# Both rounds of step 0's probing on ScalarE, with the second guess made by VectorE between the keep passes and the flag

## The chip, the cores and the metric

The kernel runs on one core of one Trainium2 chip. The metric is the device time of one execution in microseconds. Three executions of the kernel before are shown, and one more was profiled. The engines are TensorE (PE, with PEld for its weight loads), VectorE (DVE), ScalarE (ACT), GpSimd (POOL) and SyncE (SP, which issues most of the transfers). Each works through its own instructions in order, and they hand over to one another through semaphores.

## The reference, cut to what matters

The input is a matrix `x` of 3327 rows and 256 columns and a weighted adjacency of 3327 by 3327. Row-normalised `x` goes through a relu and gives `h`. A graph network of two steps runs on `h`, and its normalised output is added to `x`. In each step three products are made. Two of them multiply the features by the adjacency, scaled once by row sums and once by column sums. The third is an attention whose rows are cut off at a probability of 0.9:

```
logits = (Xa @ W1) @ W2 @ (Xa @ W3).T
keep   = the largest entries of each row, up to the one with which the softmax sum reaches 0.9
A      = softmax(where(keep, logits, -inf))
Xa     = A @ Xa
```

Each step adds `Xf @ U1 + Xb @ U2 + Xa @ U3` to the output. The costly question is, for every row of 3327 entries, at which value the cut lies. The kernel does not sort. It looks for a threshold.

## The kernel before

**Groups and slots.** The 3327 rows are 26 tiles of 128. Two tiles (`TILES`) make a group, so there are 13 groups (`GROUPS`) in each of the two steps. The loop over groups is software-pipelined in slots. Slot `g` solves the threshold of group `g` (`solve`), makes logits and exponentials of group `g + 1` (`begin`), and multiplies out the rows of group `g - 1` (`end`). Slots run from -1 to 13. In slots 1 to 11 all three parts are there; slot 0 has no `end`, slot 12 has no `begin`. Slots 3 to 10 are a loop whose body holds two slots, so VectorE jumps back after slots 4, 6 and 8. Which set of buffers holds which group alternates (`par`).

**TensorE in a slot of step 0.** For each of the two tiles it first transposes the kept row `e` in banks of four blocks (L432), waits for ScalarE to copy each bank to SBUF (L583, tile `pt`), and multiplies the copies into `ax` (L452). This is `attend`, and it starts when `kept_ready` is raised. Behind each tile's attention come that tile's logits for the next group (L462, L463), which ScalarE copies to `e` (L603). Then come the output products of both tiles (L497, L500), and last the neighbour sums `sg` of the next group (L525), whose adjacency slabs SyncE loads through two buffers.

**ScalarE in a slot of step 0**, in this order: the bank copies and the scaled result `xs` (L595) of tile 0, the seven logit copies of tile 0, the same for tile 1, the bank and result copies of the output products (L614), then for each tile of the next group half the maximum, a sample exponential and the row's exponential (L630), and at the end the early probe rounds. A round is four passes, Relu and Sign for each of the two tiles (L648), each over a row of 3327 with an accumulated sum. There are `EARLY[step]` rounds for each group: one in step 0 and two in step 1. A round starts when VectorE has written the guess into `minus_t` and raised `aim_set`, and each of its passes raises `probed`.

**VectorE in a slot of step 0**, in this order: `graph` (from L772) finishes the neighbour sums; `early_probe` (from L826) turns ScalarE's sums into a value of the partial sum and `log_step` (to L895) makes the next guess; then `probe(1)` makes a second round itself, one pass over each tile (L843), with a `log_step` of its own. The maximum of the next group's tile 0 follows (`row_max(0)`, L797), which waits for that tile's logits. Then come `bracket`, two `collect` calls (L987, L991), `row_max(1)`, `finish` (L1171, which waits for the output product), and `window`, in which the first guess for the next group is made (`first_guess`, L804 to L818, which waits for the exponentials). A flag and a loop test follow (L974 to L981), with `further_window` as the loop's body where a row is not settled. Behind the loop come `threshold` (from L1095), the two keep passes (L1138), `portions` (to its last instruction, L1133), a second flag, a branch around `share`, and `kept_ready` (L1156).

**Step 1** has the same slots, but four probes instead of two (`PROBES`), two of them on ScalarE. There the second guess is made in `keep` behind the sharing of tile 0, where `early_probe` ends in L836, which writes `minus_t`.

**SyncE and GpSimd.** SyncE loads queries and slabs and stores results in the order of the slots. GpSimd copies the neighbour sums (L676) and then issues the accumulating transfers of the column sums. Neither is touched by the diff.

Of the kernel before, what the change touches and what calls it, by code (L numbers as in the profile page):

```python
# [50 lines left out]
P_NUC = 0.9  # L51
SAMPLE = NP // 8
PROBES = (2, 4)
EARLY = (1, 2)
FIXED = 2
COLUMNS = FIXED + max(PROBES)
SEGMENTS = 8
# [3 lines left out]
PROBE_PASSES = 2 * TILES  # L61
# [17 lines left out]
def gnn_program(nc, x, adjt, w1, w2d, w3d, u1, u2, u3, gamma, beta, ident_in, out):  # L79
# [6 lines left out]
    with ExitStack() as ctx:  # L86
# [3 lines left out]
        def sem(name):  # L90
            return ctx.enter_context(nc.semaphore(name))
# [127 lines left out]
        probed = sem("probed")  # L219
# [38 lines left out]
        def rounds(step, g):  # L258

            return (EARLY[0] * (GROUPS - 1) if step else 0) + EARLY[step] * (g - 1)  # L260

# [270 lines left out]
        def _(act):  # L532
# [9 lines left out]
            for step in range(2):  # L542
# [36 lines left out]
                def slot(g, par, end, solve, begin, step=step):  # L579
# [56 lines left out]
                    if begin and solve:  # L636

                        for p in range(EARLY[step]):
                            act.wait_ge(aim_set, rounds(step, g + 1) + p + 1)
# [61 lines left out]
        def _(dve):  # L701
# [16 lines left out]
            for step in range(2):  # L718
# [22 lines left out]
                def slot(g, par, end, solve, begin, step=step):  # L741
# [9 lines left out]
                    def together(*chains):  # L751

                        while chains:
                            chains = [c for c in chains if next(c, "end") != "end"]
                            dve.drain()  # L755
# [44 lines left out]
                    def first_guess():  # L800

                        s = 1 - par
                        z, zh, A, low = Z[s], Zh[s], T[f"A{s}"], txs[s][:, 0, :, 1]
                        dve.tensor_scalar(A[:, :], z[:, :], 1.0 - P_NUC, None, ALU.mult)  # L804
                        dve.reciprocal(T["rec"][:, :], zh[:, :])
                        dve.tensor_scalar(txs[s][:, 1, :, 0], z[:, :], P_NUC, None, ALU.mult)
                        dve.tensor_scalar(txs[s][:, 1, :, 1], z[:, :], P_NUC - 1.0, None, ALU.mult)
                        dve.tensor_scalar(low, z[:, :], (1.0 - P_NUC) / NP, None, ALU.mult)
                        yield

                        dve.tensor_tensor(T["nd"][:, :], z[:, :], T["rec"][:, :], ALU.mult)
                        yield
                        dve.scalar_tensor_tensor(T["num"][:, :], T["nd"][:, :], GUESS[step] * (SAMPLE / NP) ** 2,
                                                 T["nd"][:, :], ALU.mult, ALU.mult)
                        yield
                        dve.tensor_tensor(txs[s][:, 0, :, FIXED], T["num"][:, :], low, ALU.max)
                        yield
                        last = dve.tensor_scalar(minus_t[:, :], txs[s][:, 0, :, FIXED], -1.0, None, ALU.mult)  # L818
                        if solve:
                            last.then_inc(aim_set, 1)  # L820

                    def early_probe(s, p):

                        t, A = txs[s][:, 0, :, FIXED + p], T[f"A{s}"]

                        dve.scalar_tensor_tensor(T["v"][:, :], signs[:, :], float(N), t, ALU.add, ALU.mult)  # L826
                        dve.tensor_tensor(T["zr"][:, :], Z[s][:, :], excess[:, :], ALU.subtract)
                        yield
                        dve.scalar_tensor_tensor(T["q"][:, :], T["v"][:, :], -0.5, T["zr"][:, :], ALU.mult, ALU.add)

                        dve.tensor_scalar(t, t, STRICT, None, ALU.mult)
                        yield
                        yield from next_t(txs[s], A, p)
                        if p < EARLY[step] - 1:
                            yield
                            dve.tensor_scalar(minus_t[:, :], txs[s][:, 0, :, FIXED + p + 1], -1.0, None,  # L836
                                              ALU.mult).then_inc(aim_set, 1)

                    def probe(p, s, es):

                        tx, A = txs[s], T[f"A{s}"]
                        k = FIXED + p
                        each(lambda a: dve.scalar_tensor_tensor(  # L843
                            w[:, 0:N], es[a][:, 0:N], tx[:, 0, a, k:k + 1], es[a][:, 0:N], ALU.is_le, ALU.mult,
                            accum_out=T["q"][:, a:a + 1]))
                        together(next_t(tx, A, p))

                    def next_t(tx, A, p):

                        return log_step(tx, A, p) if step == 0 else line_step(tx, A, p)  # L850
# [121 lines left out]
                    def raise_flag(rows):  # L972

                        dve.tensor_reduce(flag[:, 0:1], rows, AX_X, ALU.max)  # L974
                        dve.drain()
                        dve.transpose(flagt[:, :], flag[:, :])
                        dve.drain()
                        for k in range(P // 32):
                            dve.tensor_copy(flagr[0:1, 32 * k:32 * (k + 1)], flagt[32 * k:32 * k + 1, :])
                        dve.drain()  # L980
                        dve.tensor_reduce(flagm[:, :], flagr[:, :], AX_X, ALU.max)  # L981
                        dve.drain()
                        return dve.value_load(flagm[0:1, 0:1], min_val=0, max_val=1)
# [151 lines left out]
                    def keep():  # L1135

                        for a in range(TILES):
                            dve.scalar_tensor_tensor(es[a][:, 0:N], es[a][:, 0:N], T["t"][:, a:a + 1], es[a][:, 0:N],  # L1138
                                                     ALU.is_ge, ALU.mult, accum_out=T["mge"][:, a:a + 1])
                        together(portions())  # L1140
                        if step == 0:
                            dve.reg_mov(more, raise_flag(T["some"][:, :]))

                        def share(a):
                            dve.tensor_scalar(w[:, 0:N], es[a][:, 0:N], T["t"][:, a:a + 1], T["gc"][:, a:a + 1],
                                              ALU.is_equal, ALU.mult)
                            dve.drain()
                            dve.tensor_tensor(es[a][:, 0:N], es[a][:, 0:N], w[:, 0:N], ALU.subtract)  # L1148
                            dve.drain()

                        if step == 0:

                            with dve.If(more):
                                for a in range(TILES):
                                    share(a)
                            dve.drain().then_inc(kept_ready, TILES)  # L1156
                        else:
                            for a in range(TILES):
                                share(a)
                                dve.drain().then_inc(kept_ready, 1)  # L1160
                                if begin and a < EARLY[step] - 1:
                                    dve.wait_ge(probed, PROBE_PASSES * (rounds(step, g + 1) + a + 1))
                                    together(early_probe(1 - par, a))
# [34 lines left out]
                    if begin and not solve:  # L1198
# [3 lines left out]
                        together(first_guess())  # L1202
                        for p in range(EARLY[step]):
                            probe(p, 1 - par, e[1 - par])
                    if solve:
# [3 lines left out]
                        if end:  # L1209
                            dve.wait_ge(probed, PROBE_PASSES * (rounds(step, g) + EARLY[step]))  # L1210
                            together(early_probe(par, EARLY[step] - 1))
# [58 lines left out]
```

## Time and profile before

| what | us |
| --- | --- |
| median of three executions | 2743.35 |
| lowest and highest of them | 2741.74 and 2744.40 |
| the profiled execution | 2743.15 |
| its span in the profile | 2741.5 |
| what lies around the span | 1.65 |

The span is counted from the first to the last instruction that the profile shows. Start times in the rows count from the start of the span. Busy time is the time in which an engine had an instruction in work. Idle time is put down to the instruction that follows it, with the engine, line or transfer that released it; "issue" is idle time for which the profile shows no releaser. The granted clock is TensorE's clock as a share of its full 2.4 GHz; its lower level is 0.5, or 1.2 GHz. In a waits view, a line is the instruction that waited, behind the arrow the one that released it.

### The profile page before, as it was taken

Reading aid. Unit: us, or ns where it says so; the run is one execution under the profiler, and the core shown is the slowest. Engines: PE = TensorE matmul, PEld = TensorE weight load, DVE = VectorE, ACT = ScalarE, POOL = GpSimd, SP = SyncE. Lnnn points to the kernel's source line nnn. Section 1 sums busy time; section 2 is a strip of 40 time slices with the busy share of each in tenths; the row PEclk is TensorE's granted clock in tenths of the full one; section 3 lists DMA queues with packets and bytes.
Section 4 is the critical chain, followed back from the end, with each engine's and each line's share of the span. In section 5 each row is a group of like instructions: output and inputs, shape, how many; then the busy total and the mean of one; then the engine's idle time right before and its main releaser. Section 6 shows DMA issues by size and latency. Waiting matters only on the chain.

```text
span 2741.5 us, 31624 instructions
## 1 busy us (share of the span) xinstructions
PE 2132.9 (78%) x8490; PEld 1462.2 (53%) x8490; DVE 2091.7 (76%) x5870; ACT 1235.8 (45%) x1632; POOL 119.7 (4%) x171
## 2 busy tenths in 40 slices
PE   2759985888898989145867999595989999899655
PEld 1547764666676777033425556263565566466344
DVE  1488787787887878842488888888898888888883
ACT  3435542455444545014334655352555654654331
POOL 1010000000000000000000000000000000000001
PEclk9979997999999999568988999797999999999877
DMA  5344443344444441003220211111112111211100
GB/s 130 109 109 104 94 96 93 81 106 104 96 103 97 115 114 50 10 2 113 78 66 1 70 38 45 49 34 44 38 35 66 38 45 56 64 30 45 38 16 20
DMA packets 94434, 181.00 MB, mean 66 GB/s; under 512 B 8832, under 2 KB 54336, under 8 KB 94272
## 3 DMA queue, kind: packets, MB, share of 16 engines
q1 hardware_dynamic: 86784, 135.07, 16.5%
q0 software_dynamic: 7488, 44.31, 8.4%
q14 instruction: 125, 1.02, 0.1%
q8 instruction: 37, 0.61, 0.1%
HBM read 158.89 MB, written 20.45 MB: 65 GB/s over the span
## 4 chain that ended last, share of the span: by engine, by line
DVE 38%; PE 33%; issue 12%; ACT 9%; DVEq 5%; DMA 2%; SPq 0%; ACTq 0%; POOL 0%; POOLq 0%
PE ax L452 17%; DVE e L1138 7%; DVE w L843 5%; PE tr L432 4%; DVE w L987 4%; DVE found L991 4%; PE sg L525 3%; ACT e L603 2%; PE lg L462 2%; DVEq L755 2%; DVE e L1148 2%; DVE negmax L797 2%; PE op L497 2%; ACT junk L648 2%; ACT e L630 2%
## 5 line engine op out<-in xcount | busy, mean ns | idle before, releaser
L525 PE MATMUL sg<-feat,slab 128*128 128x257 f32 (+1 forms) x2704 | 895.4, 489 | 46.8 <-DMA slab<-in_adjt 46.8
L525 PEld LDWEIGHTS sg<-feat,slab 128*128 128x128 f32 x2704 | 508.3, 190 | 423.6 <-issue 318.7
L648 ACT ACTIVATE junk<-e,minus_t 128x3327 bf16<-128x3327 f32 x144 | 442.2, 3071 | 263.5 <-DVE minus_t L836 224.2
L583 ACT ACTIVATE pt<-tr 128x512 f32<-128x512 f32 (+1 forms) x442 | 239.1, 558 | 695.7 <-PE tr L432 693.2
L432 PE MATMUL tr<-ident,e 128*128 128x128 f32 x1352 | 211.3, 285 | 283.9 <-DVEq L1156 170.5
L452 PE MATMUL ax<-xa,pt 128*128 128x256 f32 x1352 | 343.0, 401 | 97.8 <-ACT pt L583 97.8
L432 PEld LDWEIGHTS tr<-ident,e 128*128 128x128 f32 x1352 | 175.2, 148 | 326.3 <-DVEq L1156 126.5
L452 PE MATMUL ax<-feat,pt 128*128 128x256 f32 x1352 | 329.1, 388 | 6.5 <-ACT pt L583 6.5
L452 PEld LDWEIGHTS ax<-xa,pt 128*128 128x128 f32 x1352 | 259.7, 202 | 136.5 <-ACT pt L583 64.4
L843 DVE SCALAR_TENSOR_TENSOR w<-e,tx 128x3327 f32<-128x3327 f32 x84 | 309.6, 3686 | 9.1 <-issue 2.3
L452 PEld LDWEIGHTS ax<-feat,pt 128*128 128x128 f32 x1352 | 249.7, 194 | 42.9 <-ACT pt L583 8.7
L991 DVE MAX8 found<-w 128x8 f32<-128x416 f32 (+1 forms) x512 | 258.8, 578 | 6.2 <-issue 1.7
L603 ACT ACTIVATE e<-lg 128x512 f32<-128x512 f32 (+1 forms) x364 | 190.0, 565 | 111.1 <-PE lg L463 105.7
L987 DVE SCALAR_TENSOR_TENSOR w<-e,small 128x3327 f32<-128x3327 f32 x64 | 235.8, 3684 | 5.4
L797 DVE TENSOR_REDUCE negmax<-e 128x1 f32<-128x3327 f32 x52 | 188.2, 3618 | 52.8 <-ACT e L603 49.5
L462 PE MATMUL lg<-kt,qh 128*128 128x512 f32 (+1 forms) x364 | 168.8, 464 | 48.9 <-ACT e L603 32.4
L1138 DVE SCALAR_TENSOR_TENSOR e<-e,small 128x3327 f32<-128x3327 f32 x52 | 189.5, 3682 | 2.0
L630 ACT ACTIVATE e<-e,negmax 128x3327 f32<-128x3327 f32 x52 | 159.5, 3068 | 1.7
L462 PEld LDWEIGHTS lg<-kt,qh 128*128 128x128 f32 x364 | 69.4, 191 | 143.0 <-ACT e L603 120.4
L463 PE MATMUL lg<-kt,ql 128*128 128x512 f32 (+1 forms) x364 | 140.4, 386 | 0.0
L1148 DVE TENSOR_TENSOR e<-e,w 128x3327 f32<-128x3327 f32 x28 | 101.5, 3625 | 2.1
L691 POOL TENSOR_TENSOR fin<-fin,gb 128x256 f32<-128x256 f32 x26 | 20.0, 771 | 1604.8 <-DVE fin L1195 1604.8
(251 smaller groups left out, 1804.7 us busy)
## 6 DMA issues: line engine op xcount, KB each, us to landing
slab<-in_adjt SPq DMA_DIRECT2D x104, 448.0 KB, 3.4
xa<-in_adjt POOLq DMA_DIRECT2D x52, 832.0 KB, 8.9
slab<-in_adjt SPq DMA_DIRECT2D x104, 384.0 KB, 3.2
part_dram<-part SPq DMA_DIRECT2D x26, 256.0 KB, 4.0
part<-part_dram SPq DMA_DIRECT2D x26, 256.0 KB, 3.9
xa<-in_x SPq DMA_DIRECT2D x1, 3328.0 KB, 15.3
qh<-q_hi SPq DMA_DIRECT2D x52, 64.0 KB, 2.4
ql<-q_lo SPq DMA_DIRECT2D x52, 64.0 KB, 2.5
```

Source lines behind the costliest of these rows:

```text
L432: last = pe.transpose(tr[i][:, b * P:(b + 1) * P], s, ident[:, :])
L452: last = pe.matmul(ax[:, a * D:(a + 1) * D], pt[i][:, b * P:(b + 1) * P], values, start=j == 0, stop=j == NT - 1)
L462: pe.matmul(lg[i][:, 0:n], qh[a][:, :], kt[:, c:c + n], start=True, stop=False)
L525: last = pe.matmul(dst, slab[p % 2][:, b, :], rhs, start=j == 0, stop=j == NT - 1)
L583: act.activation(pt[i][:, 0:blocks * P], tr[i][:, 0:blocks * P], ACT.Copy).then_inc(tr_copied, 1)
L603: act.activation(es[a][:, c:c + m], lg[i][:, 0:m], ACT.Copy).then_inc(lg_copied, 1)
L648: act.activation(junk[:, 0:N], es[a][:, 0:N], fn, bias=minus_t[:, a:a + 1], accum_out=into[:, a:a + 1]).then_inc(probed, 1)
L797: dve.tensor_reduce(negmax[1 - par][:, a:a + 1], e[1 - par][a][:, 0:N], AX_X, ALU.max, negate=True).then_inc(max_ready, 1)
L843: each(lambda a: dve.scalar_tensor_tensor(w[:, 0:N], es[a][:, 0:N], tx[:, 0, a, k:k + 1], es[a][:, 0:N], ALU.is_le, ALU.mult, accum_out=T[ ...
L987: dve.scalar_tensor_tensor(w[:, 0:N], es[a][:, 0:N], T["u"][:, a:a + 1], es[a][:, 0:N], ALU.is_lt, ALU.mult, accum_out=T["W"][:, a:a + 1])
L991: dve.max(found[:, a, 8 * i:8 * (i + 1)], w[:, i * SEG:min(N, (i + 1) * SEG)])
L1138: dve.scalar_tensor_tensor(es[a][:, 0:N], es[a][:, 0:N], T["t"][:, a:a + 1], es[a][:, 0:N], ALU.is_ge, ALU.mult, accum_out=T["mge"][:, a:a ...
```

## The change

`EARLY` goes from one round in step 0 to two, so that ScalarE makes both probe rounds of step 0 at the end of a slot. In slots 0 to 11 of step 0, VectorE now makes the second guess (`early_probe(1 - par, 0)`) of the next group between `portions` and the second flag. It waits there until ScalarE's first round is through. The loop in which VectorE probed itself in step 0 becomes empty in all slots but slot -1, where both rounds of group 0 are now VectorE's. The `early_probe` at the slot's start, behind `graph`, now reads the second round.

```diff
 PROBES = (2, 4)
-EARLY = (1, 2)
+EARLY = (2, 2)
 FIXED = 2
...
                         together(portions())
                         if step == 0:
+                            if begin:
+                                dve.wait_ge(probed, PROBE_PASSES * (rounds(step, g + 1) + 1))
+                                together(early_probe(1 - par, 0))
                             dve.reg_mov(more, raise_flag(T["some"][:, :]))
```

## Rows read from the trace of the kernel before

**Rows 1.** Profile page, part 1: busy time of each engine, share of the span, instructions.

```profile
PE 2132.9 (78%) x8490; PEld 1462.2 (53%) x8490; DVE 2091.7 (76%) x5870; ACT 1235.8 (45%) x1632; POOL 119.7 (4%) x171
```

**Rows 2.** Waits, 270 to 1064 us: engine, line, releaser; us in total, times, longest.

```profile
ACT pt L583 <- PE tr L432: 266.3, 112, 35.9
...
DVE small L1095 <- issue: 30.7, 10, 5.2
...
DVE negmax L797 <- ACT e L603: 19.2, 9, 4.0
```

**Rows 3.** Timeline, slot 6: start, duration, engine, line, operation, count, idle before and releaser.

```profile
608.97 0.17 DVE L1133 RECIPROCAL small<-small 128x2 f32<-128x2 f32 x1
...
613.06 1.08 ACT L583 ACTIVATE pt<-tr 128x512 f32<-128x512 f32 x2 [5.25 <-PE tr L432]
...
632.13 3.62 DVE L797 TENSOR_REDUCE negmax<-e 128x1 f32<-128x3327 f32 x1 [2.15 <-ACT e L603]
...
667.66 0.17 DVE L804 TENSOR_SCALAR small<-Z 128x2 f32<-128x2 f32 x1 [1.15 <-ACT e L630]
```

**Rows 4.** Timeline, slot 6, VectorE: the guess from the early probe, then the later probe.

```profile
614.99 0.16 DVE L826 SCALAR_TENSOR_TENSOR small<-signs,tx 128x2 f32<-128x2 f32 x1 [0.20 <-issue]
...
618.58 3.68 DVE L843 SCALAR_TENSOR_TENSOR w<-e,tx 128x3327 f32<-128x3327 f32 x1
```

**Rows 5.** Timeline, the first and the last of 12 slot turns of step 0.

```profile
196.10 0.17 DVE L1133 RECIPROCAL small<-small 128x2 f32<-128x2 f32 x1
...
200.13 0.60 ACT L583 ACTIVATE pt<-tr 128x512 f32<-128x512 f32 x1 [6.51 <-PE tr L432]
...
1064.24 0.17 DVE L1133 RECIPROCAL small<-small 128x2 f32<-128x2 f32 x1
...
1068.17 1.09 ACT L583 ACTIVATE pt<-tr 128x512 f32<-128x512 f32 x2 [5.08 <-PE tr L432]
```

**Rows 6.** Timeline, end of slot 6 and start of slot 7.

```profile
675.66 0.16 DVE L1095 TENSOR_TENSOR small<-small 128x2 f32<-128x2 f32 x1 [4.92 <-issue]
...
681.65 0.19 ACT L648 ACTIVATION_READ_ACCUMULATOR junk<-e,minus_t 128x1 f32 x1
...
686.59 0.17 DVE L1133 RECIPROCAL small<-small 128x2 f32<-128x2 f32 x1
...
686.83 0.15 DVE L974 TENSOR_REDUCE flag<-small 128x1 int32<-128x2 f32 x1
...
689.54 0.65 PE L432 MATMUL tr<-ident,e 128*128 128x128 f32 x4 [2.93 <-DVEq L1156]
...
690.31 1.08 ACT L583 ACTIVATE pt<-tr 128x512 f32<-128x512 f32 x2 [8.47 <-PE tr L432]
```

**Rows 7.** Timeline, slot 7: the same instruction after the loop's test.

```profile
749.31 0.16 DVE L1095 TENSOR_TENSOR small<-small 128x2 f32<-128x2 f32 x1 [1.32 <-issue]
```

**Rows 8.** Timeline, step 1: the second guess and the two rounds around it on ScalarE.

```profile
1636.66 0.17 DVE L836 TENSOR_SCALAR minus_t<-tx 128x2 f32<-128x2 f32 x1
...
1649.51 1.06 ACT L583 ACTIVATE pt<-tr 128x512 f32<-128x512 f32 x2
```

**Rows 9.** Timeline, slot 1: its first-guess instruction, to set against slot 6's.

```profile
256.14 0.17 DVE L804 TENSOR_SCALAR small<-Z 128x2 f32<-128x2 f32 x1 [0.77 <-ACT e L630]
```

**Rows 10.** Windows, start of slot 1: us, busy and count by engine, granted clock, DMA, GB/s.

```profile
200.00:204.00 4.00, 4.00 (x14) 3.13 (x13) 3.00 (x18) 1.19 (x2) 2.45 (x4) 0.56 0.28 27
204.00:208.00 4.00, 4.00 (x24) 3.58 (x23) 3.38 (x4) 1.20 (x2) 0.00 (x0) 1.00 0.94 183
```

**Rows 11.** Timeline, slot 0: its wait for the neighbour sums.

```profile
132.39 0.16 DVE L772 TENSOR_SCALAR small<-sg 128x1 f32<-128x1 f32 x1 [4.14 <-PE sg L525]
```

**Rows 12.** Timeline, slot 12: the second wait for the output product.

```profile
1105.79 0.43 DVE L1171 TENSOR_TENSOR part<-part,feat 128x256 f32<-128x256 f32 x1 [1.49 <-ACT part L614]
```

**Rows 13.** Timeline, slot 12: one instruction in two turns of `further_window`.

```profile
1115.76 0.25 DVE L1057 SCALAR_TENSOR_TENSOR w<-ranked,small 128x32 f32<-128x32 f32 x1
...
1146.08 0.25 DVE L1057 SCALAR_TENSOR_TENSOR w<-ranked,small 128x32 f32<-128x32 f32 x1
```

## The prediction

> **What bounds the kernel now.** I read the page's busy times first. TensorE is busy for 78% of the span, VectorE for 76%, ScalarE for 45% [rows 1]. Shares over the whole span say nothing of step 0 alone, so I went on to the waits over slots 2 to 11, then to the timeline of single slots. In the waits the reader is to see two lines. ScalarE stands 266 us in front of its bank copies, waiting for TensorE's transposes; and VectorE waits 19.2 us in 9 of 10 slots in front of `row_max(0)`, for logits that ScalarE copies [rows 2]. So VectorE, with the two passes it still makes, usually gets to `row_max(0)` before the logits do.
>
> The timeline of slot 6 shows the loop that sets the time. I cut it at two points: the end of `portions` (L1133) and ScalarE's first bank copy of the next slot. From the first copy at 613.06, bank copies and `ax` products alternate, the logits follow, then the output products, the exponentials, and VectorE's first guess at 667.66, which waited 1.15 us for them [rows 3]. That stretch is 54.60 us. In slot 1 it is 56.01 (200.13 to 256.14) [rows 5, 9]. I measured it in slots 1 to 11, of which these are two: six lie at 54.6 to 54.85, five at 55.9 to 56.3, whatever VectorE was doing. It is a chain of TensorE and ScalarE. VectorE closes the loop with threshold, keep passes and portions, 18.9 us in slot 6. Then comes the turn: from L1133 over flag, branch and `kept_ready` to transposes and the first copy. It takes 4.03 us the first time and 3.93 the last [rows 5]; the 12 turns sum to 47.6, mean 3.97.
>
> **What is removed.** From slots 0 to 12 go the two VectorE passes of L843, 3.68 us each [rows 4]; the `log_step` behind them is moved, not saved. With gaps that is 7.5 us a slot. They lie between first copy and `row_max(0)`, beside the TensorE-ScalarE chain, and `row_max(0)` already waits there [rows 2, 3]. So their removal is worth nothing in slots 1 to 11: the wait grows by what they took. In slot -1 two such passes and their guess are added. Before, VectorE waited 4.14 us for the neighbour sums at the start of slot 0 [rows 11]. That wait goes, the round moves into it, and slot 0, which VectorE bounds, ends 4.0 us sooner. If the cover there were gone, it would be 0.
>
> **What is added in front of the flag.** The wait for the first round: ScalarE's last accumulator read of slot 6 ends at 681.84, and the flag came at 686.83, so the wait finds its value there with 5.0 us to spare [rows 6]. In slot 7 VectorE comes to L1095 3.6 us sooner, after an idle of 1.32 instead of 4.92 [rows 6, 7], which leaves 1.4 us. The wait costs 0. Queued behind it are flag, branch and `kept_ready`, and TensorE waits for the last. The guess costs what it costs behind `graph`: from its first instruction at 614.99 to the one behind it at 618.58, 3.59 us [rows 4]. With 0.24 from L1133 to the next instruction [rows 6], `minus_t` is written 0.24 + 3.59 = 3.83 us after L1133.
>
> **What ScalarE's second round costs.** This is the step that decides. ScalarE works in order, and the round stands in front of the next slot's bank copies. Step 1 already has this form: `minus_t` of the second guess starts at 1636.66, and the first copy behind the four passes at 1649.51, 12.85 us later [rows 8]. Nothing hides this. Before, ScalarE idled 5.25 to 8.47 us there [rows 3, 6], but that idle time ends with `kept_ready`; the new round can only start 3.8 us behind L1133, when nearly all of it is over. TensorE transposes two banks in the meantime and then waits, as nothing in its order may pass `attend`. The new turn is 3.83 + 12.85 = 16.68 us, which is 12.71 more than 3.97. There are 12 turns (slots 0 to 11 into 1 to 12): 12 x 12.71 = 152.5 us.
>
> That the turn passes through whole: in slots 1 to 11 the chain from the first copy to L804 starts from it. In slot 12 there are no logits, but VectorE waits 1.49 us for the output product there [rows 12], so ScalarE's copies decide again. VectorE's second use of `early_probe` ends some 5 us after the round, well before the logits.
>
> **TensorE's clock.** At the start of slot 1, after TensorE had done little, the granted clock is 0.56 (close to the lower level, 1.2 GHz), and 1.00 four us later [rows 10]; that slot's chain is the long one, 56.01 against 54.60. After the change TensorE does two banks of transposes and otherwise idles some 16 us before each slot. I take every chain as long: 1.4 us more for the six short slots and slot 12, 9.9 us. Its bounds are 0 and 9.9.
>
> **Sum.** 152.5 + 9.9 - 4.0 = 158.4 us. Against the profiled execution's own 2743.15 us (span 2741.5, 1.65 around it; 0.2 below the median of the runs) this gives 2901.5 us.
>
> **What no row shows.** VectorE's program grows in every slot, and L1095 comes after a jump whose idle time is 1.32 us in one slot of the loop's body and 4.92 in the other [rows 6, 7]. The ten such idles sum to 30.7 us [rows 2], so 17.5 over 1.32 each. Where the longer code puts that jump I can't tell. If no slot pays, the time is 17.5 us lower; if those that now pay 1.32 paid 4.92, 7 x 3.6 = 25 higher. I take no change, as equal numbers of slots can move either way. The Trainium skill ("Runtime: NRT & Kernel Launch", section "Instruction fetch mechanics") says that a taken branch to a target outside the two loaded pages of instructions waits for a fetch; the trace agrees as far as two copies of the same code differ by 3.6 us there.
>
> **Rivals.**
>
> *VectorE bounds step 0, so the move helps.* For it: 76% busy. With 7.5 us off slots 1 to 11, 82 us, it would give 2661. It decides if `row_max(0)` doesn't wait and ScalarE has 12.8 us free behind the guess. Against it: 9 waits in 10 slots [rows 2], and TensorE idles only 2.93 us at the turn [rows 6], so the loop could not shrink by 7.5. The Trainium skill ("Perfetto Trace Analysis", section "Optimizing Scalar/DVE Operations") states that where VectorE is saturated, handing work to ScalarE may make sense. By it the time would be this rival's; the row of waits disagrees in step 0. Chance 0.03.
>
> *The second round hides in ScalarE's idle time.* Then the turn stays near 4 us and the time near 2743, within 0.2% (5.5 us, about what a measurement can tell here). This needs the round to start before L1133, but the guess only follows `portions`. Chance 0.02.
>
> *Slower, but another size.* The turn grows as I say, and the jump's idle times move by more than I allow, or a slot needs one `further_window` more or less (30.3 us a turn in slot 12, 1115.76 to 1146.08 [rows 13]), since ScalarE's sums are rounded otherwise. This gives 2865 to 2945. Chance 0.15.
>
> *My forecast*, with the bounds of clock (-10) and jump (-17.5 to +25): 2874 to 2927. Chance 0.80.
>
> **How the numbers follow.** The range is 2876 to 2926. It holds my forecast's bounds but for the corners where both meet, and about half of the third rival, so a little under 2 in 10 stay outside. Faster by over 0.2%: 0.03; within: 0.02; slower: 0.95.
>
> **What would show it.** L648 runs 192 times instead of 144, L843 60 instead of 84. ScalarE's first copy comes 16.7 us after L1133 in 12 turns, right behind a pass of L648. TensorE's `ax` waits some 9 us for `pt` at each slot's start, with a granted clock near 0.5. VectorE waits for `row_max(0)` about 15 us in each of slots 1 to 11, some 165 us against 19.2. Step 1 keeps its length. It is wrong if first copies come within 8 us of L1133, if the wait in front of the flag is more than 1 us, or if the chain from first copy to L804 leaves 54 to 57 us.

## The result, and the profile after

The changed kernel takes 2917.27 us (median of four executions, 2915.96 to 2918.73). The kernel before, run beside it, takes 2743.88 us. The ratio is 1.0629, with a 95% interval of 1.0612 to 1.0646: slower by 6.3%. The profiled execution took 2916.92 us, its span is 2915.2 us, and TensorE's mean granted clock is 0.890 against 0.919 before.

The page, part 1, of the changed kernel:

```profile
PE 2161.1 (74%) x8490; PEld 1484.7 (51%) x8490; DVE 2007.8 (69%) x5882; ACT 1385.7 (48%) x1728; POOL 115.8 (4%) x171
```

Against [rows 1], VectorE lost 84 us of work and ScalarE gained 150. The time went the other way. The waits of slots 2 to 11 show why. The columns are those of [rows 2].

```profile
ACT pt L583 <- PE tr L432: 185.1, 100, 4.3
DVE negmax L797 <- ACT e L603: 167.6, 10, 17.1
ACT junk L648 <- DVE minus_t L836: 97.8, 10, 35.2
...
PE ax L452 <- ACT pt L583: 89.1, 20, 8.8
...
DVE small L826 <- ACT junk L648: 67.7, 10, 7.9
...
DVE small L1095 <- issue: 29.8, 10, 5.0
```

VectorE's wait for the logits grew from 19.2 to 167.6 us: this is where its saved work went, and more. ScalarE now waits for the second guess (L836), and TensorE for ScalarE's copies, up to 8.8 us at a time. The next rows are the timeline of slot 6, to be set against [rows 3] and [rows 6].

```profile
673.17 0.17 DVE L1133 RECIPROCAL small<-small 128x2 f32<-128x2 f32 x1
673.50 0.16 DVE L826 SCALAR_TENSOR_TENSOR small<-signs,tx 128x2 f32<-128x2 f32 x1 [0.16 <-issue]
...
677.11 0.17 DVE L836 TENSOR_SCALAR minus_t<-tx 128x2 f32<-128x2 f32 x1
...
677.39 3.07 ACT L648 ACTIVATE junk<-e,minus_t 128x3327 bf16<-128x3327 f32 x1 [5.36 <-DVE minus_t L836]
...
689.95 0.18 ACT L648 ACTIVATION_READ_ACCUMULATOR junk<-e,minus_t 128x1 f32 x1
690.04 1.06 ACT L583 ACTIVATE pt<-tr 128x512 f32<-128x512 f32 x2
690.16 0.16 DVE L826 SCALAR_TENSOR_TENSOR small<-signs,tx 128x2 f32<-128x2 f32 x1 [7.70 <-ACT junk L648]
690.67 3.78 PE L452 MATMUL ax<-feat,pt 128*128 128x256 f32 x8 [8.62 <-ACT pt L583]
...
711.29 3.62 DVE L797 TENSOR_REDUCE negmax<-e 128x1 f32<-128x3327 f32 x1 [16.63 <-ACT e L603]
...
746.81 0.17 DVE L804 TENSOR_SCALAR small<-Z 128x2 f32<-128x2 f32 x1 [1.15 <-ACT e L630]
```

The turn from L1133 to the first bank copy is 690.04 - 673.17 = 16.87 us, where it was 4.09. The guess is ready after 3.94 us, and the copy stands right behind the four passes, 12.93 us later. The stretch from there to the first guess is 746.81 - 690.04 = 56.77 us, where it was 54.60.

The clock at such a turn is in the windows at the start of slot 7, with the columns of [rows 10]:

```profile
772.00:776.00 4.00, 1.28 (x6) 0.87 (x5) 1.18 (x6) 3.97 (x3) 0.00 (x0) 0.50 0.02 4
776.00:780.00 4.00, 0.00 (x0) 0.00 (x0) 0.70 (x4) 3.97 (x3) 2.50 (x4) 0.50 0.29 25
780.00:784.00 4.00, 2.10 (x5) 1.73 (x6) 2.00 (x18) 2.34 (x4) 0.00 (x0) 0.50 0.90 180
784.00:788.00 4.00, 4.00 (x14) 3.25 (x14) 1.35 (x9) 0.60 (x1) 0.86 (x1) 0.58 1.04 213
788.00:792.00 4.00, 4.00 (x24) 3.53 (x23) 0.00 (x0) 1.19 (x2) 0.86 (x1) 1.00 1.03 208
```

TensorE idles while ScalarE makes the round, and the granted clock falls to 0.50, its lower level of 1.2 GHz. The first copy comes at 781.27; from 784 to 788 the mean clock is still 0.58, and only the window from 788 on has 1.00.

Last, where the 173.8 us between the two spans lie. Step 0 ends when VectorE sums the columns (L723), at 1242.38 before and at 1407.55 after:

```profile
1407.55 3.61 DVE L723 TENSOR_REDUCE w<-xa 128x26 f32<-128x3328 f32 x1
```

| part | before | after | difference |
| --- | --- | --- | --- |
| slot 0 ends at | 196.10 | 192.47 | -3.6 |
| 12 turns | 47.58 | 199.64 | +152.1 |
| first copy to first guess, slots 1 to 11 | 608.4 | 626.0 | +17.6 |
| first guess to the end of `portions`, slots 1 to 11 | 216.1 | 214.8 | -1.3 |
| slot 12 without its turn | 118.9 | 120.5 | +1.6 |
| from there to L723 | 55.3 | 54.1 | -1.2 |
| from L723 to the end of the span | 1499.1 | 1507.7 | +8.6 |

The last line is a surprise, since the diff changes nothing that runs in step 1. Rows of step 1 after the change:

```profile
1592.77 0.25 DVE L1098 SCALAR_TENSOR_TENSOR w<-ranked,small 128x32 f32<-128x32 f32 x1 [2.11 <-issue]
...
2069.38 0.42 DVE L786 TENSOR_TENSOR gr<-sg,feat 128x256 f32<-128x256 f32 x1 [1.82 <-issue]
...
2335.55 0.16 DVE L1095 TENSOR_TENSOR small<-small 128x2 f32<-128x2 f32 x1 [4.35 <-issue]
```

These are idles of VectorE in front of instructions that wait for nothing the profile shows. The ones at L1098 and L786 don't exist before, and L1095's was 3.55 us in its place. The page's queue of instruction transfers has 141 packets after and 125 before.

### The profile page after: what moved, and what is told of

It reads as the page before. It is cut to its first block, busy times and chain, and to the rows that moved or that the text cites. A ratio compares the mean times of both kernels' runs of the same rounds, so it can differ in the third digit from the quotient of the medians.

```text
span 2915.2 us, 31788 instructions
## 1 busy us (share of the span) xinstructions
PE 2161.1 (74%) x8490; PEld 1484.7 (51%) x8490; DVE 2007.8 (69%) x5882; ACT 1385.7 (48%) x1728; POOL 115.8 (4%) x171
## 4 chain that ended last, share of the span: by engine, by line
DVE 37%; PE 30%; issue 16%; ACT 10%; DVEq 5%; DMA 2%; ACTq 0%; SPq 0%; POOL 0%; POOLq 0%
PE ax L452 16%; DVE e L1138 7%; DVE w L843 5%; DVE w L987 4%; DVE found L991 4%; PE tr L432 4%; ACT junk L648 3%; DVEq L755 2%; ACT e L603 2%; PE lg L462 2%; DVE e L1151 2%; DVE negmax L797 2%; PE op L497 2%; PE sg L525 2%; ACT pt L583 1%
## 5 line engine op out<-in xcount | busy, mean ns | idle before, releaser
L648 ACT ACTIVATE junk<-e,minus_t 128x3327 bf16<-128x3327 f32 x192 | 589.6, 3071 | 382.5 <-DVE minus_t L836 336.9
L432 PE MATMUL tr<-ident,e 128*128 128x128 f32 x1352 | 223.7, 297 | 320.5 <-DVEq L1159 206.1
L452 PE MATMUL ax<-feat,pt 128*128 128x256 f32 x1352 | 343.8, 401 | 107.4 <-ACT pt L583 107.4
L432 PEld LDWEIGHTS tr<-ident,e 128*128 128x128 f32 x1352 | 185.6, 155 | 364.5 <-DVEq L1159 133.2
L452 PEld LDWEIGHTS ax<-feat,pt 128*128 128x128 f32 x1352 | 259.7, 202 | 148.0 <-ACT pt L583 85.6
L843 DVE SCALAR_TENSOR_TENSOR w<-e,tx 128x3327 f32<-128x3327 f32 x60 | 221.1, 3684 | 5.2
## 6 DMA issues: line engine op xcount, KB each, us to landing
xa<-in_x SPq DMA_DIRECT2D x1, 3328.0 KB, 15.8
```

Of the source, the lines that this page charges most:

```text
L432: last = pe.transpose(tr[i][:, b * P:(b + 1) * P], s, ident[:, :])
L452: last = pe.matmul(ax[:, a * D:(a + 1) * D], pt[i][:, b * P:(b + 1) * P], values, start=j == 0, stop=j == NT - 1)
L648: act.activation(junk[:, 0:N], es[a][:, 0:N], fn, bias=minus_t[:, a:a + 1], accum_out=into[:, a:a + 1]).then_inc(probed, 1)
L843: each(lambda a: dve.scalar_tensor_tensor(w[:, 0:N], es[a][:, 0:N], tx[:, 0, a, k:k + 1], es[a][:, 0:N], ALU.is_le, ALU.mult, accum_out=T[ ...
```

## The experiments

In all of them, turn means L1133 to ScalarE's first bank copy, and chain means first copy to the first guess (L804). Line numbers in rows are those of each kernel. Ratios are to the kernel before, run beside, with 95% intervals.

**1. The second guess behind the hand-over.** The changed kernel, with the guess moved behind `kept_ready`.

```diff
-                            if begin:
-                                dve.wait_ge(probed, PROBE_PASSES * (rounds(step, g + 1) + 1))
-                                together(early_probe(1 - par, 0))
                             dve.reg_mov(more, raise_flag(T["some"][:, :]))
...
                             dve.drain().then_inc(kept_ready, TILES)
+                            if begin:
+                                dve.wait_ge(probed, PROBE_PASSES * (rounds(step, g + 1) + 1))
+                                together(early_probe(1 - par, 0))
```

> The changed kernel, but VectorE raises the second flag and hands the kept rows to TensorE first, and only then makes the second guess. Theory (ScalarE's second round stands in front of the next slot's bank copies): the hand-over comes 3.8 us sooner and helps nothing, while the round starts later by the flag and the branch, about 2.7 us, so the turn grows from 16.6 to about 19.3 us in 12 turns: +32 us, about 2949 us. Rival (what costs is that the guess delays the hand-over): 12 x 3.8 = 46 us less, about 2871 us.

Measured: 2948.21 us, ratio 1.0742 [1.0724, 1.0760]. The turn is longer, 230.1 us over 12:

```profile
685.74 0.17 DVE L1133 RECIPROCAL small<-small 128x2 f32<-128x2 f32 x1
...
704.91 1.06 ACT L583 ACTIVATE pt<-tr 128x512 f32<-128x512 f32 x2
```

That is 19.17 us. So what counts is when ScalarE's round starts. Giving TensorE its work sooner is worth nothing, as TensorE soon stands before ScalarE's copies anyway.

**2. Only the guess moved.** The kernel before, with the guess in front of the flag, but the second round still made by VectorE.

```diff
+                            if begin:
+                                dve.wait_ge(probed, PROBE_PASSES * (rounds(step, g + 1) + 1))
+                                together(early_probe(1 - par, 0))
                             dve.reg_mov(more, raise_flag(T["some"][:, :]))
...
-                        if end:
+                        if end and step:
                             dve.wait_ge(probed, PROBE_PASSES * (rounds(step, g) + EARLY[step]))
```

> The kernel before with one part of the change alone: the second guess is made between the keep passes and the flag, but VectorE still makes the second round itself at the start of the next slot, as before. Theory: the guess costs what it delays the hand-over, 3.6 us in each of 12 turns, 43 us, with 0 to 10 us for TensorE's lower clock behind a longer idle time: 2786 to 2797 us; the other 120 us of the change are ScalarE's round. Rival (the wait and the guess in front of the flag are the whole cost, the round hides): about 2900 us. Rival (the hand-over isn't on the path): 2744 us.

Measured: 2791.34 us, ratio 1.0166 [1.0149, 1.0183]. The turns sum to 89.6 us, 42.0 more than before, and the chains to 8.6 more. So of 152 us in the turn, 42 come from VectorE's guess in front of the hand-over, and the other 110 from the round.

**3. Half of the round.** The changed kernel, with ScalarE making the two passes of tile 0 alone in the second round, and VectorE the one pass of tile 1 at the slot's start.

```diff
+                            half = step == 0 and p == 1
-                            for a in range(TILES):
+                            for a in range(1 if half else TILES):
...
+                            if step == 0:
+                                dve.scalar_tensor_tensor(w[:, 0:N], es[1][:, 0:N], tx[:, 0, 1, FIXED + 1:FIXED + 2], es[1][:, 0:N],
+                                                         ALU.is_le, ALU.mult, accum_out=T["sgt"][:, 1:2])
+                                dve.drain()
```

> The changed kernel, but of the second round in step 0 ScalarE makes only tile 0's two passes, and VectorE makes one pass of its own for tile 1 at the start of the next slot. Theory (ScalarE's round in front of the bank copies): two passes of 3.19 us fewer shorten each turn by 6.4 us, from 16.6 to about 10.2; VectorE's pass of 3.7 us lies in its wait for logits and costs nothing: 12 x 6.4 = 77 us less, about 2840 us, and the second half of the slots' growth stays. Rival (VectorE sets the time): one pass more of 3.8 us in 11 slots, about 2959 us.

Measured: 2812.79 us, ratio 1.0245 [1.0228, 1.0262].

```profile
720.24 0.17 DVE L1137 RECIPROCAL small<-small 128x2 f32<-128x2 f32 x1
...
730.43 1.06 ACT L583 ACTIVATE pt<-tr 128x512 f32<-128x512 f32 x2
```

The turn is 10.19 us and the twelve sum to 121.9, 77.7 less: two of ScalarE's passes a turn, 6.4 us, as the theory has it. Another 27 us went that it doesn't explain. Of these, 9.8 lie between the first guess and the end of `portions`, 6.1 in the chains and about 13 in step 1, which runs the same instructions as before. The next run shows a like gain at the first and the last of these places.

**4. VectorE's two passes put back.** The changed kernel, and VectorE makes the two passes again in the old place. Their sums are not used, so the result stays that of ScalarE's round.

```diff
+                            if step == 0:
+                                each(lambda a: dve.scalar_tensor_tensor(
+                                    w[:, 0:N], es[a][:, 0:N], tx[:, 0, a, FIXED + 1:FIXED + 2], es[a][:, 0:N], ALU.is_le, ALU.mult,
+                                    accum_out=T["sgt"][:, a:a + 1]))
                             dve.wait_ge(probed, PROBE_PASSES * (rounds(step, g) + EARLY[step]))
                             together(early_probe(par, EARLY[step] - 1))
```

> The changed kernel with VectorE's two passes of the second round put back at the place where they were, beside ScalarE's round; their sums are not used. Theory (the passes that were removed lay beside the chain of TensorE and ScalarE): VectorE waits 4.5 to 7.7 us for ScalarE's round and then some 15 us for the logits, so 7.5 us more of work in a slot changes nothing: 2917 us within 3. Rival (VectorE bounds step 0): 7.5 us in each of 11 slots, +82 us, about 2999 us.

Measured: 2891.05 us, ratio 1.0530 [1.0512, 1.0547]. Both missed. With more work on VectorE the kernel is 26 us faster.

```profile
709.70 3.62 DVE L797 TENSOR_REDUCE negmax<-e 128x1 f32<-128x3327 f32 x1 [16.31 <-ACT e L603]
...
749.62 0.16 DVE L1095 TENSOR_TENSOR small<-small 128x2 f32<-128x2 f32 x1 [1.32 <-issue]
```

The passes cost nothing, as `row_max(0)` still waits 11.5 to 17 us in each slot. So the step "their removal is worth nothing" holds. But L1095 in slot 6 now follows an idle of 1.32 us, where the changed kernel has 3.96 to 4.96 in the even slots. Slots 4, 6, 8 and 10 got 3 to 4 us shorter, and step 1 got 13 us shorter with nothing changed in it. What differs for step 1 is that VectorE's program is 24 instructions longer ahead of it. That became a theory of its own, tested in 7 and 8.

**5. No second round at all.** The kernel before, with one probe instead of two in step 0. It leaves out the second probe; the loop of further windows then settles what is open.

```diff
-PROBES = (2, 4)
+PROBES = (1, 4)
```

> The kernel before with the second round of step 0 left out altogether (no passes, no second guess; the loop of further windows still settles every row). Only the removal of VectorE's work is tried, with nothing put on ScalarE. Theory (that work was hidden beside the chain of TensorE and ScalarE): slots 1 to 11 without a further window keep their 73.6 to 77.9 us; slot 0, which VectorE bounds, gets some 8 us shorter; each further window more costs 30 us: about 2735 us plus 30 for each. Rival (VectorE bounds step 0): each of those slots loses 7.5 to 11.7 us, about 2620 to 2660 us plus 30 for each window more.

Measured: 3085.51 us, ratio 1.1247 [1.1222, 1.1271], with 15 further windows in step 0 instead of 3. Twelve more at about 30 us each make 3095 us by the theory and 2980 to 3020 by the rival. Two successive slots with one further window each:

```profile
671.41 0.17 DVE L1133 RECIPROCAL small<-small 128x2 f32<-128x2 f32 x1
...
696.66 3.62 DVE L797 TENSOR_REDUCE negmax<-e 128x1 f32<-128x3327 f32 x1 [11.22 <-ACT e L603]
...
777.45 0.17 DVE L1133 RECIPROCAL small<-small 128x2 f32<-128x2 f32 x1
```

Such a slot takes 106.04 us. In the kernel before, slot 3, which has one window too, takes 105.71 with both passes in it. So 7.4 us of VectorE's work, taken away with nothing added, gained nothing.

**6. The same trade in step 1.** The kernel before, with one round of step 1 on ScalarE instead of two; VectorE makes the other probes.

```diff
-EARLY = (1, 2)
+EARLY = (1, 1)
```

> The kernel before with one round on ScalarE in step 1 too, so that VectorE makes the second of the four there: the reverse of the change, in the other step. Theory (such a round helps where VectorE sets the time and hurts where TensorE and ScalarE do; in step 1 VectorE is busy for about 86% of a slot and TensorE waits): two VectorE passes more, 7.5 us in each of 12 slots, less the 1 us that VectorE waits there for ScalarE: about +79 us, 2822 us. Rival (a round in front of the bank copies costs its length in step 1 too): 12 x 12.85 us come back against 90 us, 2680 us.

Measured: 2816.16 us, ratio 1.0266 [1.0237, 1.0294]. Step 1 is 74.4 us longer. One window over step 1, first of this kernel and then of the one before (after the length come busy time and count of PE, PEld, DVE, ACT and POOL, then the clock):

```profile
1242.00:2811.00 1569.00, 1211.72 (x4320) 751.65 (x4320) 1280.13 (x3072) 560.08 (x802) 57.63 (x78) 0.89 0.15 45
```

```profile
1242.00:2737.00 1495.00, 1211.79 (x4320) 752.43 (x4320) 1194.31 (x3084) 707.80 (x899) 57.55 (x78) 0.92 0.15 47
```

VectorE's work grows by 85.8 us and the step by 74. In step 1 VectorE sets the time, and a round on ScalarE pays there. In step 0 it costs. The change copies a good trade into the stage where its premise is missing.

**7. Only the place of step 1's code.** The changed kernel, with 229 instructions behind a branch that is always taken, ahead of VectorE's step 1. They never run.

```diff
+                    dve.reg_mov(more, 0)
+                    with dve.If(more):
+                        for _ in range(229):
+                            dve.drain()
                     for i in range(2):
                         dve.wait_ge(cols_added[i], 16 * NT)
```

> The changed kernel with a branch over 229 instructions on VectorE, never run, put ahead of step 1, which moves VectorE's code of step 1 by 232 places, to 256 behind where it stood in the kernel before (the change moved it by 24). Theory (step 1 took 8.5 us more because its code lies otherwise in the pages in which instructions are fetched): step 1, from the column sums to the end, goes back from 1507.7 to 1499 us, with up to 5 us for the branch: 2909 to 2914 us. Rival (step 1 is longer for another reason): step 1 stays at 1507 or more, 2917 to 2922 us.

Measured: 2902.98 us, ratio 1.0585 [1.0561, 1.0608]. Step 1 is 16.8 us shorter than in the changed kernel; step 0 is as it was, within 2.4 us. So the place of the code moves step 1 by more than the 8.6 us that were to be explained, and beyond the branch that skips them no instruction that runs was added. The way was expected, the size wasn't: step 1 came to 1490.9 us, not to 1499. So a shift of 256 places in all against the kernel before doesn't bring that kernel's time back. As step 1 here is 8 us shorter than in the kernel before and runs the same instructions, place is enough to account for the 8.6 us; that nothing else adds to them isn't shown.

**8. The kernel before, shifted.** 28 instructions that never run ahead of VectorE's step 0, and 14 ahead of step 1, in the form of run 7.

> The kernel before, with 28 instructions that never run (behind a branch that is always taken) ahead of VectorE's loops of step 0 and 14 more ahead of step 1, so that the last slot body of step 0 and all of step 1 lie at the places in VectorE's program that they have in the run with the two passes put back. Nothing that runs is changed. Theory (the place of the code sets the idle time after the further-window loop and in step 1): the wait in front of the threshold falls from about 4.9 us to 1.3 us in the slots 4, 6, 8 and 10, and step 1 from 1494.9 to about 1491: 2722 to 2732 us. Rival (the 26 us that went with the passes came from the passes, not from places): 2741 to 2747 us.

Measured: 2718.58 us, ratio 0.9910 [0.9894, 0.9927]: the kernel before, and 0.9% faster. L1095 is line 1103 here. Its rows in slots 4, 6 and 8, to be set against the 4.92 of [rows 6]:

```profile
513.33 0.16 DVE L1103 TENSOR_TENSOR small<-small 128x2 f32<-128x2 f32 x1 [1.34 <-issue]
...
661.50 0.16 DVE L1103 TENSOR_TENSOR small<-small 128x2 f32<-128x2 f32 x1 [1.32 <-issue]
...
809.31 0.16 DVE L1103 TENSOR_TENSOR small<-small 128x2 f32<-128x2 f32 x1 [1.32 <-issue]
```

Step 0 ends 20.7 us sooner, of which 14.9 lie between the first guess and the end of `portions`. Step 1 is 4.0 us shorter, at 1495.0 us. In run 4, whose place it was given, it took 1494.9. The time is a little below the 2722 to 2732 us expected, and the rival falls: some 25 us can come from places alone. The sum of idles that the prediction named as its open cost, 17.5 us, can be won back almost whole.

**9. TensorE kept busy, twice.** The changed kernel, with dummy products on TensorE in step 0, 24 before a group's first transposes and in the first try 32 behind them, in the second 8.

```diff
+                        if step == 0 and a == 0:
+                            wait(pe, op_copied, per_tile(step, g - 1, a))
+                            spin(24)
                         pe.wait_ge(kept_ready, per_tile(step, g - 1, a) + 1)
                         for k in range(PASSES + 1):
+                            if step == 0 and a == 0 and k == 1:
+                                spin(32)
```

> The changed kernel with TensorE kept busy while it waits: 24 products into the free output bank before the hand-over and 32 behind the first two banks of transposes, in step 0; nothing reads them. Theory (the chain from the first bank copy to the first guess grew from 54.6 to 56.9 us because TensorE comes out of the wait at its lower clock): the granted clock stays at 1.00, the chain falls to 54.6 to 55.2, the turn stays at 16.6: 12 x 2 = 24 us less, about 2893 us. Rival (the chain grew for another reason): no change, 2917 us, or more where the products run past the end of ScalarE's round.

Measured: 3021.56 us, ratio 1.1013 [1.0988, 1.1037]. The products ran past ScalarE's round, and the second bank copy waited 10.30 us for the next transposes. From each first copy on the granted clock was 1.00, but the price of the clock can't be read from it: too many products.

> The changed kernel, with dummy products on TensorE in step 0 (24 before the first transposes of a group, 8 between them and the first product, 0.43 us each), so that they end about when ScalarE's second round ends. It tells what the fallen clock costs. Theory (the chain after the turn is 56.9 us instead of 54.6 because it starts at the low clock): granted clock 1.00 all through, turn still 16.6 us, chain 54.5 to 55.3 us in each of the 11 slots, so 18 to 26 us less: about 2895 us. Rival (the chain's 2.3 us come from something else, such as the VectorE work in the turn): the chain stays at 56.5 to 57.2 us and the time at 2917 us within 4.

Measured: 2900.85 us, ratio 1.0567 [1.0550, 1.0585]; turns as before, 199.7 us in all. The chains sum to 610.8 us, 15.2 less. Two slots stand against each other, slot 3 and slot 7. First the row that ends TensorE's idle time in each, then their windows:

```profile
387.88 2.50 PE L461 MATMUL ax<-feat,pt 128*128 128x256 f32 x5 [3.79 <-ACT pt L592]
...
776.56 2.00 PE L461 MATMUL ax<-feat,pt 128*128 128x256 f32 x8 [2.08 <-ACT pt L592]
```

```profile
387.00:391.00 4.00, 3.12 (x7) 2.52 (x8) 2.71 (x22) 1.32 (x4) 0.86 (x1) 0.50 1.04 213
776.00:780.00 4.00, 3.44 (x18) 3.04 (x19) 2.93 (x23) 1.59 (x4) 0.00 (x0) 1.00 1.04 213
```

In slot 3 the clock fell to 0.50 in spite of the products, and the chain is 57.31 us. In slot 7 it stayed at 1.00 and the chain is 54.59. Over the 11 slots, five lie at 54.6 to 54.8 us, four at 55.0 to 56.5 and two, slots 3 and 4, at 57.3 to 57.4. The clock fell in slots 3, 4, 9 and 11 and in no other of the 11; their chains are the four longest, 56.26 us and more. So the clock makes the chain's 2.3 us, and the theory's size, 18 to 26 us, needed all slots to stay warm, which they didn't. In slot 13, which has no round, the products stand in the way and cost some 4 us.

**10. A wait taken out of VectorE's way in the kernel before.** The first guess, with its wait for the exponentials, moved from `window` to just ahead of `threshold`.

```diff
-                        if first and begin:
-                            dve.wait_ge(e_ready, per_tile(step, g + 1, TILES))
-                            together(first_guess())
...
-                        together(threshold())
+                        if begin:
+                            dve.wait_ge(e_ready, per_tile(step, g + 1, TILES))
+                            together(first_guess(), threshold())
+                        else:
+                            together(threshold())
```

> The kernel before, with the next group's first guess (and its wait for the exponentials) taken out of the further-window pass and made just ahead of the threshold. Theory (what counts is whether VectorE's work stands in its own queue ahead of a wait that ends late): in the kernel before VectorE waits for the exponentials in front of the first guess for 21.2 us over 12 places; behind the flag those waits are over, ScalarE's first round starts later but still ends before ScalarE has to copy the first bank of the next attention, so 10 to 20 us go: 2722 to 2733 us. Rival (the round that starts later holds up the bank copies, as the second round does in the changed kernel): the turn grows from 4.0 us and the time is 2743 us or more.

Measured: 2711.43 us, ratio 0.9886 [0.9869, 0.9902]. It gained, the wait is gone and the turn stays 3.9 us. But the gain is larger than expected, 9.3 us of it lie in step 1 (where the guess moved too), and of the 23.4 us in step 0, 14.2 lie in slots 2, 4, 6, 8 and 10 (slot 6: 77.62 to 74.95 us), where the longer of the jump's idles were. So much of it may be place. To part the two, the last run shifts this kernel as run 8 shifts the one before: 51 instructions that never run ahead of step 0 and 199 ahead of step 1, in the form of run 7. The blocks in its expectation are those of the Trainium skill ("Runtime: NRT & Kernel Launch", section "Instruction fetch mechanics"), which states that instructions are loaded in blocks of 256. No run here shows that size.

> The kernel of the first guess behind the loop, with 51 instructions that never run ahead of VectorE's step 0 and 199 more ahead of step 1. In that kernel the even slots still take 2 us longer from the first guess to the next group's start than the odd ones (14.1 against 12.1 us). Theory (this too is the place of the last slot body, whose loop ended 0.28 of a 256-instruction block behind a block's start and now ends 0.49 behind, as in the shifted kernel before): the even slots fall to about 12.4 us, step 1, put back to the same place within a block, keeps its 1490 us within 5: 2698 to 2708 us. Rival (the 2 us are work or a wait of the even slots, or the place within a block is not what counts): 2709 to 2716 us.

Measured: 2704.18 us, ratio 0.9850 [0.9836, 0.9863]. The fastest of all. The end of `portions` in successive slots, in this kernel and in the shifted kernel before:

```profile
595.57 0.17 DVE L1138 RECIPROCAL small<-small 128x2 f32<-128x2 f32 x1
...
668.00 0.17 DVE L1138 RECIPROCAL small<-small 128x2 f32<-128x2 f32 x1
...
742.37 0.17 DVE L1138 RECIPROCAL small<-small 128x2 f32<-128x2 f32 x1
```

```profile
598.79 0.17 DVE L1141 RECIPROCAL small<-small 128x2 f32<-128x2 f32 x1
...
672.41 0.17 DVE L1141 RECIPROCAL small<-small 128x2 f32<-128x2 f32 x1
...
746.60 0.17 DVE L1141 RECIPROCAL small<-small 128x2 f32<-128x2 f32 x1
```

Slot 6 takes 72.43 against 73.62 us, slot 7 74.37 against 74.19. Over slots 5 to 11 this kernel is 6.3 us ahead, 0.9 a slot, and over all of step 0 7.5; so in step 0 that is about what the moved guess is worth with both kernels shifted, if place costs the two the same. The other 7.3 us lie in step 1, where place and moved guess aren't parted.

## Why the prediction was right, and where it missed

The forecast was 2901.5 us; measured were 2917.27, 15.8 more and inside the range of 2876 to 2926. In its profiled execution the change costs 173.8 us (2916.92 against 2743.15), where the sum had 158.4. The two misses that count, 9.3 us on the clock and 8.6 in step 1, point the same way. Each went beyond what the sum allowed for its own term. The range held them because it left up to 25 us for the idles of step 0's jump, which hardly moved; to that extent it held by luck.

**The removal is worth nothing.** Right. Runs 4 and 5 show it from both sides: the passes put back cost nothing, and the round left out gains nothing.

**The turn.** Right: +152.1 us against 152.5, a mean of 16.64 against 16.68. Its terms hold too, 3.94 us to `minus_t` (forecast 3.83) and 12.93 from there to the copy (12.85). Runs 1, 2 and 3 move the turn by what each part is worth. The wait in front of the flag found its value there, with 0.16 us in front of L826. Slot 0 gave 3.6 of the 4.0 us, and its wait for the neighbour sums, 4.14 us before, is gone.

**TensorE's clock.** The term was mis-sized. "I take every chain as long", that is as 56.01 us, gave 9.9 us. The chains are 56.7 to 57.2 us, and slot 12 has 1.6 us more, together 19.2 us. The row behind the estimate had the clock rise from 0.56 to 1.00 by 204, four us behind its first copy at 200.13 [rows 5, 10]. After the change its mean is still 0.58 from three to seven us behind the first copy, so more of the chain's start runs at the lower level. The second try of run 9 shows that it is the clock: where it stayed at 1.00 the chains are 54.6 to 55.1 us. The kernel before shows it too. Around the first copy the clock was below 1.00 in slots 1, 3, 4, 5 and 9, the five long chains, and 1.00 in the six short ones. Two of its windows, at the start of slots 3 (chain 56.05) and 7 (54.61):

```profile
353.00:357.00 4.00, 4.00 (x13) 3.12 (x13) 3.11 (x16) 1.20 (x2) 1.62 (x4) 0.50 0.00 0
690.00:694.00 4.00, 3.67 (x22) 3.09 (x21) 1.12 (x6) 1.66 (x3) 0.00 (x0) 1.00 0.01 4
```

The bound "0 and 9.9" excluded the true value, because a chain that had started cold after a turn of 4 us was taken for the longest there is. By its own sign, a chain that leaves 54 to 57 us, the prediction was wrong here: slots 4, 7 and 11 took 57.1 to 57.2.

**Step 1.** "Step 1 keeps its length" failed: +8.6 us. The text had the place of the code as an open cost, but only for the jump of step 0. There it came to nothing (-1.3 us), and the time that the sum missed lies in step 1 instead. Runs 7 and 8 show that instructions that never run move step 1 by 4 to 17 us and step 0 by 21. The rows of step 1 show four new idles of 1.7 to 2.1 us and three at L1095 that grew by 0.6 to 0.8, with the same number of VectorE's instructions; which rule places them stays open. The Trainium skill ("Runtime: NRT & Kernel Launch", section "Instruction fetch mechanics") says that a taken branch whose target lies outside the two loaded pages waits for a fetch. Runs 7 and 8 agree in kind: in slots 2 to 10, the even ones, the idle behind the same jump is 3.6 to 5.0 us in the one and 1.3 us in the other.

**The wait for `row_max(0)`.** Forecast about 15 us, measured 16.6 to 17.1 in slots 1 to 11. It is the clock again: the logits come 21.25 us behind the first copy in slot 6, where they came after 19.07.

**The rivals.** VectorE doesn't bound step 0, and a round can't hide there. The Trainium skill ("Perfetto Trace Analysis", section "Optimizing Scalar/DVE Operations") states that where VectorE is saturated, handing work to ScalarE may make sense. In step 1 run 6 agrees, 74.4 us for taking that away. In step 0 its condition isn't met, as VectorE waits for the logits there, in 9 of 10 slots before the change [rows 2] and in all of them after it. The count of further windows did not change, 3 in step 0 in both kernels.

## What to carry to other kernels

Ask of each stage which engine its waits end on before work is moved. The same round pays 74 us in step 1, where VectorE sets the time, and costs 165 in step 0, where a chain of TensorE and ScalarE does. Where the receiving engine works in order, the price isn't its busy time but how far the new work's last input lies behind the moment at which its next work could have started. And a difference of up to 1% between two versions of a kernel with loops can be the place of the code: shift one of them by instructions that never run before a gain or a loss is put down to the edit.

## What the runs showed of the hardware

**Code that never runs moves the time.** 42 instructions in front made the kernel before 24.7 us faster (2718.58 against 2743.24 beside it), and 229 made step 1 of the changed one 16.8 us shorter. Over the eleven kernels here whose step 1 runs the same instructions, it took 1491 to 1508 us, from L723 to the span's end. In the kernels before and after, the idle behind the further-window loop is 1.3 to 1.4 us in the odd slots from 1 to 11 and 4.0 to 5.2 in the even ones from 2 to 10, for copies of the same code.

**The clock fell in one slot and not in its like, and was slow to come back.** In the second try of run 9 it fell in slot 3 and stayed at 1.00 in slot 7, with the same products in both. The idle time just before the first `ax` products doesn't tell them apart: slot 3 fell after 3.79 us and slots 9 and 11 after 2.1, while slot 5 kept 1.00 after 2.78. In the changed kernel the clock was at 1.00 again some 6 us behind the first copy of slot 7, and the 11 chains took 2.1 to 2.6 us more than the 54.60 of a warm one.
